# One fused pass over a Mamba, WKV and feed-forward layer: four batches in one step, large weights through a ring

## The diff under test

The two passes become one program, with 64 slots in a step as before. In step i it runs the scan of batch i, the projections of batch i+1, the output projection, first norm and WKV of batch i-1, the feed-forward layer and second norm of batch i-2, and the third norm of batch i-3; steps -2 to 18 are all written out, where there were loops. x1, x2 and x3 stay in SBUF, in one of three buffers of a batch. Six large weights are no longer held: for every batch they are loaded anew from DRAM, in pieces of up to eight 128x128 blocks (512 KB), through a ring of six. Gate, up and down are first turned from integers to floats, once, and stored to DRAM. WKV runs in two halves of the channels. Each statistic takes four accumulated matmuls; before, GpSimd added the four chunks ahead of one. ScalarE applies norm_w to the input, which was folded into the weights, and moves the feed-forward gate to SBUF and takes one silu over it there.

```diff
+RING, PIECE, NX = 6, 8, 3
+FIRST, LAST = -2, B + 3
-JOBS = [("rms", 0, 1, "A"), ("out", 0, 2 * EC, "C"), ("mean", 0, 1, "T"), ("dl", 2, QC, "B"),
...
+JOBS = [("rms", 0, 4, 1), ("out", 0, 16, -1), ("sk", 3, 8, 0), ("out", 1, 16, -1), ("mean3", 0, 4, -3),
+        ("mean2", 0, 4, -2), ("dl", 2, 2, 0), ("in", 0, 8, 1), ("mean", 0, 4, -1), ("in", 1, 8, 1),
+        ("var3", 0, 4, -3), ("var2", 0, 4, -2), ("in", 2, 8, 1), ("sk", 0, 8, 1), ("in", 3, 8, 1),
+        ("gate", 0, 8, -2), ("dl", 3, 2, 0), ("var", 0, 4, -1), ("gate", 1, 8, -2), ("gate", 2, 8, -2),
+        ("gate", 3, 8, -2), ("gate", 4, 8, -2), ("gate", 5, 4, -2), ("sk", 1, 8, 1), ("up", 0, 8, -2),
+        ("up", 1, 8, -2), ("proj", 0, 16, 1), ("up", 2, 8, -2), ("dl", 0, 2, 1), ("up", 3, 8, -2),
+        ("up", 4, 8, -2), ("up", 5, 4, -2), ("down", 0, 22, -2), ("dl", 1, 2, 1), ("sk", 2, 8, 1),
+        ("down", 1, 22, -2)]
...
+BY_DVE, BY_ACT, BY_POOL = 3, 5, 9
+WKV = (END["var", 0] + X_DVE + 1, END["var", 0] + X_DVE + 19)
+LOAD_XA, LOAD_XS, STORE = -2 * SLOTS + 12, 32, END["var3", 0] + 7
...
+        ring = sb("ring", [P, RING, PIECE, P])
+        xs = [sb(f"xs{m}", [P, DC, L]) for m in range(NX)]
...
+            def load_ring(r):
+                name, idx, b, x0, n = RSEQ[r]
+                if r >= RING:
+                    was, widx, wb, _, _ = RSEQ[r - RING]
+                    if ENDS_JOB[r - RING]:
+                        sp.wait_ge(full[was], at(wb, PER[was], widx))
+                    else:
+                        sp.wait_ge(s["ring_used"], USED[r - RING])
...
+                sp.dma_start(ring[:, r % RING, 0:n], src[:, x:x + n]).then_inc(s_ring[r % RING], 16)
...
+            for i in range(FIRST, LAST):
+                for k in range(SLOTS):
...
+                    for r in DONE_IN.get((i, k), ()):
+                        if r + RING < len(RSEQ):
+                            load_ring(r + RING)
...
+                for c in range(DC):
+                    ins = nc.scalar.activation(xa[:, c], xa[:, c], ACT.Identity, scale=norm_w[:, c:c + 1])
...
+                for n, c in enumerate(chunks(idx)):
+                    ins = nc.scalar.activation(h_sb[:, c], bank_of("gate", idx, b)[:, n], ACT.Identity,
+                                               scale=s_gate[:, c:c + 1])
...
+                    if f is not None:
+                        act.wait_ge(s["gate_read"], at(f, 6, 5))
+                        nc.scalar.activation(h_sb[:], h_sb[:], ACT.Silu).then_inc(s["silu_f"], 1)
...
+                if x < weight_blocks(name, x + 1):
+                    r = RPOS[name, idx, b, x // PIECE * PIECE]
+                    if x % PIECE == 0:
+                        pe.wait_ge(s_ring[r % RING], 16 * (r // RING + 1))
+                    lhs = ring[:, r % RING, x % PIECE]
```

More of the change, by code:

```diff
@@ L98, in plan @@
         done += n
-        end[name, idx] = slot
+        end[name, idx] = slot - SLOTS * ahead
     return pieces, end
 PIECES, END = plan()
[L106 to L122, removed]
@@ L125, in before_in_bank, with batch_at, weight_blocks @@
[L125 to L136, removed]
+def batch_at(i, k, tau):
+    b, rest = divmod(SLOTS * i + k - tau, SLOTS)
+    return b if rest == 0 and 0 <= b < B else None
+def weight_blocks(name, n):
+    if name in ("in", "sk", "out", "gate", "up", "down"):
+        return n
+    return EC if name == "proj" else 0
@@ new lines, in sequence @@
+def sequence():
+    jobs, ring, done_in = [], [], {}
+    for i in range(FIRST, LAST):
+        for name, idx, n, ahead in JOBS:
+            if 0 <= i + ahead < B:
+                jobs.append((name, idx, i + ahead))
+        for k in range(SLOTS):
+            for j, lo, hi in PIECES[k]:
+                name, idx, n, ahead = JOBS[j]
+                if 0 <= i + ahead < B:
+                    blocks = weight_blocks(name, n)
+                    for x in range(lo, min(hi, blocks)):
+                        if x % PIECE == PIECE - 1 or x == blocks - 1:
+                            x0 = x // PIECE * PIECE
+                            done_in.setdefault((i, k), []).append(len(ring))
+                            ring.append((name, idx, i + ahead, x0, x + 1 - x0))
+    return jobs, ring, done_in
@@ new lines @@
+SEQ, RSEQ, DONE_IN = sequence()
+POS = {job: n for n, job in enumerate(SEQ)}
+SIZE = {(name, idx): n for name, idx, n, _ in JOBS}
+ENDS_JOB = [x0 + n == SIZE[name, idx] for name, idx, _, x0, n in RSEQ]
+USED = [sum(not e for e in ENDS_JOB[:r + 1]) for r in range(len(RSEQ))]
+RPOS = {(name, idx, b, x0): r for r, (name, idx, b, x0, _) in enumerate(RSEQ)}
+W_IN, W_SK, W_OUT, W_D1, W_ALL = 0, 32, 64, 96, 104
+F_GATE, F_UP, F_DOWN, F_ALL = 0, 44, 88, 132
+F_PIECES = [(f, min(PIECE, F_ALL - f)) for f in range(0, F_ALL, PIECE)]
@@ new lines @@
+BY_DVE, BY_ACT, BY_POOL = 3, 5, 9
+CONV_DVE, CONV_POOL, REFINE, RN_POOL = 6, 8, 6, 11
+SOFT_ACT, GAP_DVE, BEND_ACT, SOFT_POOL, SOFT_SP = 5, 7, 9, 13, 11
+SQ_ACT, X_DVE = 7, 6
+SQ_A = -SLOTS - 2
+SILU_G = END["sk", 3] + 8
+SILU_F = END["gate", 5] + 6
+SILU_X = SILU_F - 3 * SLOTS
+WKV = (END["var", 0] + X_DVE + 1, END["var", 0] + X_DVE + 19)
+LEAVE = 0
+LOAD_BC = (-12, -8, -4, 0)
+LOAD_XA, LOAD_XS, STORE = -2 * SLOTS + 12, 32, END["var3", 0] + 7
+LOAD_V = (WKV[1] + 14 - SLOTS, WKV[0] + 14)
+RAW, RAW_DVE, RAW_STORE = 7, 5, 6
@@ L191, in pass1 @@
-        names = ("weights zero_id const neg_exp neg_ready norm_folded xa_in xr_in sqa ln_a rstd_a "
+        rstd = {n: sb("rstd_" + n, [P, 1, L]) for n in ("var", "var2", "var3")}
+        v_in = sb("v_in", [P, QC, L])
+        pp_den = sb("pp_den", [P, QC, L])
+        base = sb("base", [P, QC, L])
+        e1_num = sb("e1_num", [P, QC, L])
+        e2_n2 = sb("e2_n2", [P, QC, L])
+        e1b = sb("e1b", [P, QC, L])
+        e2b_ev = sb("e2b_ev", [P, QC, L])
+        aa = sb("aa", [P, 1 + QC * L])
@@ new lines, in build @@
+        bb_dr = sb("bb_dr", [P, 1 + QC * L])
+        r0 = sb("r0", [P, QC, L])
+        h_sb = sb("h_sb", [P, HC, L])
+        stage = [h_sb[:, 4 * m:4 * m + 4].rearrange("p c (k t) -> p (c k) t", t=P) for m in range(2)]
+        ah_ps = [pb(f"ah_ps{m}", [P, G, L]) for m in range(2)]
+        y_ps = pb("y_ps", [P, QC, L])
+        job_ps = [pb(f"job_ps{m}", [P, QC, L]) for m in range(BANKS)]
+        names = ("weights zero_id const neg_exp neg_ready dec_exp decay_ready xa_in sqa xn ln_a rstd_a "
@@ L201, in pass1, with bank_of @@
+        s_xs = [sem(f"s_xs{m}") for m in range(NX)]
+        s_raw = [sem(f"s_raw{m}") for m in range(2)]
         block = ctx.enter_context(nc.Block())
[L203 to L211, removed]
+        def bank_of(name, idx, b):
+            return job_ps[POS[name, idx, b] % BANKS]
@@ L213, in _, with chunks, flat, half @@
+        def chunks(idx):
+            return range(2 * idx, min(2 * idx + 2, HC))
+        def flat(t):
+            return t.rearrange("p c t -> p (c t)")
+        def half(t, h):
+            return t[:, QC * h:QC * h + QC]
         @block.sync
         def _(sp):
[L215 to L218, removed]
@@ L228, in both_halves @@
                 sp.wait_ge(s["dx"], at(b, QN, q))
                 for to in range(2):
[L230 to L260, removed]
-                    for g in range(4):
[L262 to L267, removed]
-                                         bc_d[i + 1, M2 * t + 2 * g:M2 * t + 2 * g + 2].partition_broadcast(H)
-                                         ).then_inc(s_bc[g], 16)
@@ L270, in _, with store_bc @@
-            steps(sp, step)
-            sp.wait_ge(s["x1_stored"], 16 * B)
+                    for part in range(2):
+                        sp.dma_start(dx[to * H:(to + 1) * H, q % 2, part::2],
+                                     v_sb[part * H:(part + 1) * H]).then_inc(s["dx_in"], 16)
+            def store_bc(b):
+                sp.wait_ge(s["bc_read"], at(b, 1))
+                sp.dma_start(bc_d[b, :, 0], bc[0:N, :]).then_inc(s["bc_stored"], 16)
+                sp.dma_start(bc_d[b, :, 1], bc[N:2 * N, :]).then_inc(s["bc_stored"], 16)
@@ new lines, in load_bc @@
+            def load_bc(b, g):
+                if g == 0:
+                    sp.wait_ge(s["bc_stored"], at(b, 32, 31))
+                if b > 0:
+                    sp.wait_ge(s["u"], at(b - 1, UNITS, 3 * M2 + 2 * g + 1))
+                    sp.wait_ge(s["hc"], at(b - 1, UNITS, 3 * M2 + 2 * g + 1))
+                for t in range(2):
+                    sp.dma_start(bcs[t * H:(t + 1) * H, 2 * g:2 * g + 2],
+                                 bc_d[b, M2 * t + 2 * g:M2 * t + 2 * g + 2].partition_broadcast(H)
+                                 ).then_inc(s_bc[g], 16)
@@ new lines, in square, with rstd_of @@
+            def square(b, mean, var, sq, last):
+                act.wait_ge(center[mean], at(b, 1))
+                if last is not None and last[1] >= 0:
+                    act.wait_ge(full[last[0]], at(last[1], 1))
+                nc.scalar.activation(sq[:], xs[b % NX][:], ACT.Square).then_inc(sqd[var], 1)
```

(262 more changed lines are left out.)

1028 lines of the change are left out of this document (353 added, 675 removed).

## The program it belongs to

```python
# 1. Mamba layer; E=1024 channels, N=16 states, K=4 taps; x is the input
rn = resid * rsqrt(mean(resid*resid) + EPS) * norm_w
skip, x_in = rn @ skip_w.T, rn @ in_w.T
x = silu(conv_b + causal depthwise convolution of x_in)
delta = softplus(x @ wd1.T @ wd2.T + wd2_b)
A, Bm, Cm = -exp(A_log), x @ wB.T, x @ wC.T
h[l] = exp(delta[l,:,None]*A) * h[l-1] + (delta[l]*x[l])[:,None] * Bm[l]   # scan over 256 tokens
y = (einsum('ben,bn->be', h, Cm) + x*W_D) * silu(skip)
x1 = layernorm(x + (resid + y @ out_w.T))
# 2. WKV: a scan over tokens of keys x1 and values ctx, in 512 channels
x2 = layernorm(x1 + wkv(time_decay, time_first, x1, ctx))
# 3. feed-forward layer, hidden size 1408, weights W = (wq - 128) * scale
x3 = layernorm(x2 + (silu(x2 @ Wgate.T) * (x2 @ Wup.T)) @ Wdown.T)
```

## Baseline

| what | value |
|---|---|
| time, median of 3 runs | 3322.64 us |
| the profiled execution's own time | 3321.88 us |
| its span in the profile | 3320.1 us |
| TensorE busy | 2656.3 us (80%) |
| VectorE busy | 2531.4 us (76%) |
| GpSimd busy | 2110.1 us (64%) |
| ScalarE busy | 1848.4 us (56%) |
| moved by DMA | 169.07 MB |

### Its profile

How to read it: one execution, slowest core, us unless ns; L and a number is a source line. 1 busy time by engine, 2 the same in 40 slices (tenths; PEclk the granted TensorE clock), 3 DMA queues, 4 the chain that set the end, 5 groups by cost and what they waited for, 6 DMA issues and landing times. The chain is left out here.

```text
span 3320.1 us, 34461 instructions
## 1 busy us (share of the span) xinstructions
PE 2656.3 (80%) x10592; PEld 1719.4 (52%) x10592; DVE 2531.4 (76%) x1943; ACT 1848.4 (56%) x3831; POOL 2110.1 (64%) x1225
## 2 busy tenths in 40 slices
PE   4678787777778778777777787763599999999998
PEld 3334343344434434344343444312488888888887
DVE  2898998988989999899898999993555564655541
ACT  2666666666666666666666666652343434434331
POOL 2777878778787787778877878771343443433431
PEclk9788999998998999899898998965799999999999
DMA  3231221312213122122131221313000100001000
GB/s 117 64 70 32 70 64 32 83 43 66 64 38 77 45 63 67 46 65 62 47 76 44 58 70 32 77 38 142 20 26 20 35 22 25 32 19 37 20 13 13
DMA packets 101825, 169.07 MB, mean 51 GB/s; under 512 B 13888, under 2 KB 80192, under 8 KB 100928
## 3 DMA queue, kind: packets, MB, share of 16 engines
q1 hardware_dynamic: 101696, 167.67, 19.0%
HBM read 83.34 MB, written 17.30 MB: 30 GB/s over the span
## 5 line engine op out<-in xcount | busy, mean ns | idle before, releaser
L556 POOL TENSOR_TENSOR u<-dx,bcs 128x1024 f32<-128x1024 f32 x512 | 1223.3, 2408 | 260.8 <-DMA dx<-v_sb 145.5
L432 DVE TENSOR_TENSOR_SCAN ah_ps<-ah_ps,u 128x1024 f32<-128x1024 f32 x512 | 1172.1, 2289 | 125.9 <-ACT ah_ps L288 102.5
L288 ACT ACTIVATE ah_ps<-delta,neg_a 128x256 f32<-128x256 f32 x2048 | 868.9, 468 | 642.8 <-DVE hc L442 634.5
L711 PE MATMUL y_ps<-hc,pick 128*64 128x512 f32 x2048 | 618.0, 685 | 278.8 <-DVE hc L442 277.7
L442 DVE TENSOR_TENSOR hc<-ah_ps,bcs 128x1024 f32<-128x1024 f32 x512 | 624.2, 1219 | 13.8 <-DVE ah_ps L432 1.9
L634 PE MATMUL job_ps<-rn,in_w 128*128 128x256 f32 x1024 | 291.5, 428 | 119.3 <-DVE xr L490 70.8
L711 PEld LDWEIGHTS y_ps<-hc,pick 128*64 128x64 f32 x2048 | 109.6, 146 | 508.7 <-DVE hc L442 425.5
L634 PEld LDWEIGHTS job_ps<-rn,in_w 128*128 128x128 f32 x1024 | 202.2, 209 | 274.2 <-issue 146.4
L1119 PE MATMUL gu_ps<-x,gate_w 128*128 128x256 f32 x1408 | 334.5, 381 | 11.7 <-DVE x L934 10.9
L1119 PE MATMUL gu_ps<-x,up_w 128*128 128x256 f32 x1408 | 332.6, 379 | 0.0
L846 ACT ACTIVATE g_sb<-gu_ps,s_gate 128x256 f32<-128x256 f32 x176 | 83.2, 474 | 429.9 <-PE gu_ps L1119 429.3
(11 more groups left out here) (132 smaller groups left out, 3075.7 us busy)
## 6 DMA issues: line engine op xcount, KB each, us to landing
bcs<-bc_d SPq DMA_DIRECT2D x128, 256.0 KB, 3.9
dx<-v_sb SPq DMA_DIRECT2D x256, 128.0 KB, 2.5
delta<-e_sb SPq DMA_DIRECT2D x256, 127.5 KB, 2.6
xa<-in_x SPq DMA_DIRECT2D x16, 512.0 KB, 3.5
xr<-in_x SPq DMA_DIRECT2D x16, 512.0 KB, 4.2
x_d<-xr SPq DMA_DIRECT2D x16, 512.0 KB, 2.6
k_sb<-x_d SPq DMA_DIRECT2D x16, 512.0 KB, 3.3
v_in<-in_ctx SPq DMA_DIRECT2D x16, 512.0 KB, 3.5
```

Source lines behind the costliest of these rows:

```text
L288: ins = nc.scalar.activation(ah_ps[k // 2 % 2][:, g], delta[:, q % 2, g], ACT.Exp, scale=neg_a[:, G * q + g, m:m + 1])
L432: nc.vector.tensor_tensor_scan(ah, ah, u[:, v % DEEP].rearrange("p g t -> p (g t)"), 0.0, ALU.mult, ALU.add).then_inc(s["scan"], 1)
L556: nc.gpsimd.tensor_tensor(u[:, v % DEEP], dx[:, q % 2], bcs[:, m, 0:1].to_broadcast([P, G, L]), ALU.mult).then_inc(s["u"], 1)
L711: ins = nc.tensor.matmul(y_ps[half * H:(half + 1) * H], pick[:], hc[:, v % DEEP, half::2], start=False, stop=(n == M2 - 1))
```

## A guess before measuring

VectorE's work was taken as the bound: 16 steps of 170 us make 2725 us, with filling of 65 us and about 200 us behind the last scan some 2980. The forecast was 2970 us, 2820 to 3190 in 8 of 10.

## Timing with the edit

New time over old: 1.0412, so slower.

The fused kernel takes 3457.09 us (median of 4 runs, 3455.91 to 3467.59) against 3322.64 us before: a ratio of 1.0412, 95% interval 1.0391 to 1.0432. It is slower by 4.1%, where 2970 us was forecast.

The account below looks back on a forecast made before the run.

Parts of the forecast that it names:

- The bound: Whole fused step: VectorE's work sets it, 155 us at 91% busy, so 170 us a step and 2725 us for 16.
- VectorE's sum: VectorE's work per batch: 124 us from the scan stretch, 28 us from the other, 3 us for WKV in halves.
- busy share of the old first pass: VectorE busy 1985 of 2185 us in the first pass, 91%, taken over for the fused step.
- short jobs would fill gaps: In the scan: fuller ScalarE queues would widen the time lost to decays (48 us in 1000), while short jobs fill gaps.
- The rival: TensorE's matmuls wait in order for ring pieces, state sums behind hold the scan: 195 us a step, 3380 us; slower had 0.12.
- The bandwidth: DMA queue: the ring adds 15.5 MB a batch, 58 us a step on top of about 35, and it fits.
- TensorE's sum: TensorE's work per batch: 112 us of matmuls at 0.22 us each plus 19 us of state sums, about 131 us, below VectorE.
- Filling and emptying: Before the first scan 65 us and something for first weights; behind the last scan about 200 us.

## Review

### Why the prediction was wrong

The main cause of the outcome: the fused kernel is slower because its three engines wait for each other in a circle around three PSUM banks. Putting VectorE's convolution two slots earlier in its queue, with all work unchanged, took the time from 3457 to 3232 us, from 4.1% slower to 2.9% faster than the kernel before. These 225 us are not quite half of the 487 by which the forecast missed.

- **The bound.** The prediction took VectorE's sum, 155 us a batch, and its busy share of the old first pass, 91%, for a step of 170 us. The sum was nearly right: 161 us. The share was not: 77%, for a step of 210 us once all stages run, 40 us more than forecast; the first steps, with stages still missing, took 144 to 200 us. This is the step that failed. The 91% belonged to 18 jobs in a step; with 36 jobs through the same three banks, the next use of an in-projection's bank came 1.8 slots behind its end, where it had been 4.7, while VectorE's queue came to read it 6 slots behind as ever (a step has 64 slots). The waits for it had been short before, 3.6 us at most; now TensorE stood for the bank (5 and 10 us in a row), ScalarE for TensorE, the decays and the scan for ScalarE, and the next convolution behind the scan. The prediction saw only that short jobs would fill gaps; that they also wait in order for banks, it didn't count. (The Trainium skill, PSUM — Partial Sum Buffer, section Specifications (TRN2), gives eight banks of 2 KiB in a partition; the program's two scan tiles of 128x1024 floats, its y tile and its three job tiles fill them, so a fourth job bank was not to be had.)
- **The rival.** In-order waits of TensorE that hold the scan were named as the way to slower, at 195 us a step, but for pieces of the ring. With only the ring's first six pieces loaded, in place of all others, the kernel still took 3382 us: the ring costs 75 us, most likely through transfers of dx that queue behind its waits. So TensorE's in-order waits did make it slower, but for banks. The bandwidth was judged rightly: 400 MB took 40.3% of the 16 DMA engines' time.
- **TensorE's sum** was mis-sized: 131 us forecast, 175 measured. The matmul rows of the state sums are four a unit, which makes 64 pairs a batch and not 32 (38.7 us by the 619 us of their group, not 19), and the other rows were more than counted (576 a batch for 508) and took more than 0.22 us each (0.24, at a granted clock of 0.92). It decided little: with 62 of a batch's 132 feed-forward matmuls left out, TensorE was busy 18 us a step less and a step got 5 us shorter; with the waits of the circle cut first, 17 us less and 3 us shorter.
- **Filling and emptying** were right: 82 us before the first scan and 184 us behind the last one's start, for 265 forecast. (With 16 steps of 170 us these terms add to 2990 us, where the prediction wrote 2980; that changes nothing here.)
- **What stays open.** With the convolution earlier and, besides, one of ScalarE's squares four slots later, the kernel took 3201 us and a step 190 us, still 20 more than forecast. VectorE then waits 29 us a step, spread over decays, WKV's exponentials, the state sums and ScalarE's part of the convolution; which of them could go was not tried. Nor was the ring left out together with these two edits: alone, that shortened the second half of a step, which they leave as it is, from 106 to 100 us.

### What to carry to other kernels

A busy share is a property of the schedule in which it was measured: when more jobs go through the same buffers, work out first how many slots lie between the end of a job and the next use of its buffer, compare it with the place of the read in the reader's queue, and look at how much too late the read comes: 1.3 slots did little harm here, 4.2 held three engines. Where several in-order queues pass buffers on to each other, follow one turn of the waits through the timeline to the first that isn't explained by another; here the place of three short instructions was worth 225 us. A large part of an engine's work left out (18 us a step here, for 5 back) tells whether its busy time is the limit or only fills the waits.

The Trainium skill, Perfetto Trace Analysis, section Optimization Strategy, says that the same gap repeating on an engine that should be saturated can mean too few buffers. The trace agrees: VectorE, which the forecast took to be full, stood 10 to 11 us for the decays in every step, and TensorE 10 us for a bank; but no buffer had to be added, only the read of one put earlier.

### What the runs showed of the hardware

TensorE's granted clock was lower behind a long stand. With the change, TensorE stood 5.06 us for the bank, and in the next 2.2 us its clock was 0.50, the lower of its two levels (1.2 GHz); with the convolution earlier it stood 0.78 us there, and the clock was 1.00 (2.4 GHz). The same four matmul rows took 1.91 us in the first case and 1.03 us in the second, so this wait cost more than its own length:

```profile
1486.30:1488.50 2.20, 2.19 (x5) 1.82 (x6) 2.17 (x2) 0.00 (x0) 0.64 (x1) 0.50 0.00 0
```
```profile
1487.29 1.91 PE L1067 MATMUL y_ps<-xc,skip_d 128*128 128x256 f32 x4
```
```profile
1403.50:1405.10 1.60, 1.54 (x8) 1.13 (x10) 1.60 (x1) 1.39 (x4) 1.60 (x1) 1.00 0.74 195
```
```profile
1404.07 1.03 PE L1067 MATMUL y_ps<-xc,skip_d 128*128 128x256 f32 x4
```

On average from 1000 to 2000 us the granted clock was 0.92 with the change, 0.96 with the convolution earlier and the square later and TensorE busy 90%, and 0.88 when matmuls were left out of the change and the engine was busy 76%. The busy share alone doesn't tell it: the kernel before had 0.92 at 78% in the same stretch. With the matmuls left out, those of the down projection that stayed added 0.30 us each in place of 0.26, and the 62 saved 18 us a step, where 29 had been expected from their count.

VectorE's operations of one shape differed in length: from 1000 to 2000 us, over 128x512 floats, the additions of WKV's numerator and of its denominator were (count, busy, mean of one in ns, idle before):

```profile
L638 DVE TENSOR_TENSOR e_num<-e_num,e_n 128x512 f32<-128x512 f32 x9 | 16.5, 1831 | 0.0
...
L638 DVE TENSOR_TENSOR pp_den<-pp_den,e_n 128x512 f32<-128x512 f32 x10 | 6.7, 674 | 0.0
```

So an addition took 1831 or 674 ns on average by where it stood. The Trainium skill, SBUF — State Buffer, section SBUF: two separate sides, states that VectorE with two SBUF inputs and a GpSimd instruction that reads SBUF exclude each other at a shared pair of ports for a whole instruction. The trace agrees: 33 of the 64 additions of the run took 1.3 us or more, and each of these began while a GpSimd instruction ran and ended 0.53 to 0.56 us behind its end, like the one of 2.48 us below; the others took 0.67 or 0.68 us, with GpSimd at rest or within 0.09 us of its end.

```profile
1170.53 2.36 POOL L873 TENSOR_TENSOR u<-dx,bcs 128x1024 f32<-128x1024 f32 x1
...
1170.96 2.48 DVE L638 TENSOR_TENSOR e_num<-e_num,e_n 128x512 f32<-128x512 f32 x1
```

No run moved the two apart.
